# Routed feed-forward on one core: the order of the groups' two layers, and two shared regions for the sorted rows

## The edit

The order of the stages becomes (0, 1), (0, 3), (1, 1), (0, 5), (1, 3), (1, 5), where a pair is (layer, group): a group's second layer runs ahead of the first layer of the next group but one. The second gathers of tiles 2 to 4 come ahead of the first gathers of group 5. The three DRAM buffers for sorted rows become two regions of 19 pairs each, used by turns; from the third stage on, GpSimd's first scatter of a stage waits until the last pair of the stage two before has been turned. 38 pairs are cleared in place of 53. The small buffers for the routing (`z`, `top`, `marked`) hold 2 + 9 tiles in place of 2 x 9. The orders of all five engines are written anew; the filler products go from 114 to 125.

The diff, cut to its core; of TensorE's order the end before, and two stretches after, are shown:

```diff
 
 GROUPS = (("D", 2), ("S", 7), ("D", 2), ("S", 9), ("D", 2), ("S", 8), ("D", 2))
 
-STAGES = ((0, 1), (0, 3), (0, 5), (1, 1), (1, 3), (1, 5))
+STAGES = ((0, 1), (0, 3), (1, 1), (0, 5), (1, 3), (1, 5))
 
 
 
 MEETS = """
-G2 G3 G4 G5 G6 G7 G8 G11 G12 G13 G14 G15 G16 G17 G18 G19 G22 G23 G24 G25 G26 G27 G28 G29 F2 F3 F4 F5 F6 F7 F8
+G2 G3 G4 G5 G6 G7 G8 G11 G12 G13 G14 G15 G16 G17 G18 G19 F2 F3 F4 G22 G23 G24 G25 G26 G27 G28 G29 F5 F6 F7 F8
 F11 F12 F13 F14 F15 F16 F17 F18 F19 F22 F23 F24 F25 F26 F27 F28 F29
 """.split()
...
@@ -67,8 +67,13 @@
     C3_RING = 8
     XT_RING, IN_RING, OUT_RING, MET_RING, H_RING, W_RING = 3, 3, 2, 3, 3, 2
     PAIRS = {q: ((TOPK * P * SIZE[q] + L * (P - 1)) // P + 1) // 2 for q in SORTED}
+
+    REGION = {stage: n % 2 for n, stage in enumerate(STAGES)}
+    ROOM = [max(PAIRS[q] for n, (_, q) in enumerate(STAGES) if n % 2 == region) for region in range(2)]
+
+    HALF = [max(SIZE[0::2]), max(SIZE[1::2])]
     MOST = 4 * ((max(PAIRS.values()) + 1) // 2)
-    CLEARS = {q: -(-n // CLEAR) for q, n in PAIRS.items()}
+    CLEARS = [-(-n // CLEAR) for n in ROOM]
     ROUTES = R * L
     ZP = ROUTES + SC
     VP = D + ROUTES
...
@@ -121,8 +126,8 @@
 
     x_rows = x.rearrange("b (n p) d -> p (b n) d", p=P)
     out_rows = out.rearrange("b (n p) d -> p (b n) d", p=P)
-
-    sorted_in = {q: nc.dram_tensor(f"sorted_in{q}", (2 * PAIRS[q] * P, D), F32, kind="Internal").ap() for q in SORTED}
+    sorted_in = [nc.dram_tensor(f"sorted_in{region}", (2 * ROOM[region] * P, D), F32, kind="Internal").ap()
+                 for region in range(2)]
     sorted_out = {(layer, q): nc.dram_tensor(f"sorted_out{layer}_{q}", (2 * PAIRS[q] * P, D), F32,
                                              kind="Internal").ap() for layer in range(2) for q in SORTED}
 
...
@@ -363,15 +368,15 @@
                 src = (w1_t, w2_t)[c // (L // 2)].rearrange("(k p) n -> p k n", p=P)[:, :, pair_cols(c % (L // 2))]
                 sp.dma_start(wstage[:, n, :, :], src).then_inc(w_in[n], 16)
 
-            def cl(q, part):
-
-                pairs = min(CLEAR, PAIRS[q] - part * CLEAR)
-                rows = sorted_in[q][2 * part * CLEAR * P:2 * (part * CLEAR + pairs) * P, :]
+            def cl(region, part):
+
+                pairs = min(CLEAR, ROOM[region] - part * CLEAR)
+                rows = sorted_in[region][2 * part * CLEAR * P:2 * (part * CLEAR + pairs) * P, :]
                 if part == 0:
                     sp.wait_ge(zeros_ready, 1)
                 sp.dma_start(rows.rearrange("(p n) d -> p n d", p=P),
                              zeros.rearrange("p (a d) -> p a d", a=1).to_broadcast([P, 2 * pairs, D])
-                             ).then_inc(cleared[q], 16)
+                             ).then_inc(cleared[region], 16)
 
             def ld(k):
                 layer, q, j = PAIR[k]
@@ -384,7 +389,7 @@
                         sp.wait_ge(sent2[place], 48 * ((end - place) // H_RING + 1))
                 if k >= IN_RING:
                     sp.wait_ge(done["tb"], count("tb", k - IN_RING))
-                src = sorted_in[q][2 * j * P:2 * (j + 1) * P, :]
+                src = sorted_in[REGION[layer, q]][2 * j * P:2 * (j + 1) * P, :]
                 sp.dma_start(block_in[:, n, :, :], src.rearrange("(b p) d -> p b d", p=P)
                              ).then_inc(block_loaded[n], 16)
 
...
@@ -484,15 +489,24 @@
                 nc.gpsimd.tensor_tensor(lo, wstage[:, c % W_RING, :, :], hi.bitcast(F32), ALU.subtract
                                         ).then_inc(done["wbP"], 1)
 
+            def region_free(layer, q):
+
+                n = STAGES.index((layer, q))
+                if n < 2:
+                    pool.wait_ge(cleared[n], 16 * CLEARS[n])
+                else:
+                    before_layer, before_q = STAGES[n - 2]
+                    pool.wait_ge(done["tb"], STAGE_AT[before_layer, before_q] + PAIRS[before_q])
+
             def X(t):
                 q, s = GROUP_OF[t], SORTED_TILES.index(t)
                 if t == FIRST[q]:
-                    pool.wait_ge(cleared[q], 16 * CLEARS[q])
+                    region_free(0, q)
                     pool.wait_ge(done["so3"], count("so3", q))
                 pool.wait_ge(done["xc"], count("xc", t))
                 for r in range(TOPK):
                     nc.gpsimd.indirect_dma_start(
-                        out=sorted_in[q], in_=xb[:, t, :], in_offset=None,
+                        out=sorted_in[REGION[0, q]], in_=xb[:, t, :], in_offset=None,
                         out_offset=bass.IndirectOffsetOnAxis(ap=row_at[:, s, 0, r:r + 1], axis=0)
                     ).then_inc(sent1[q], 16)
 
@@ -517,22 +531,24 @@
 
             def Y(t):
                 q, s = GROUP_OF[t], SORTED_TILES.index(t)
+                if t == FIRST[q]:
+                    region_free(1, q)
                 pool.wait_ge(done["ge"], count("ge", t))
                 for r in range(TOPK):
                     nc.gpsimd.indirect_dma_start(
-                        out=sorted_in[q], in_=hid[:, s % H_RING, :], in_offset=None,
+                        out=sorted_in[REGION[1, q]], in_=hid[:, s % H_RING, :], in_offset=None,
                         out_offset=bass.IndirectOffsetOnAxis(ap=row_at[:, s, 1, r:r + 1], axis=0)
                     ).then_inc(sent2[s % H_RING], 16)
 
-            r1(0), r1(1), r2(0), r1(2), r1(3), r2(1), X(2), X(3), X(4), X(5), X(6), X(7), X(8), r2(2), r1(4)
-            r1(5), r2(3), X(11), X(12), X(13), X(14), X(15), X(16), X(17), X(18), X(19), r2(4), r1(6)
-            meet("G", 2), meet("G", 3), meet("G", 4), r2(5), X(22), X(23), X(24), X(25), X(26), X(27)
-            meet("G", 5), X(28), X(29), Y(2), meet("G", 6), Y(3), Y(4), meet("G", 7), meet("G", 8), Y(5), Y(6)
-            meet("G", 11), meet("G", 12), Y(7), meet("G", 13), Y(8), meet("G", 14), Y(11), Y(12), meet("G", 15)
-            meet("G", 16), meet("G", 17), Y(13), meet("G", 18), Y(14), Y(15), Y(16), meet("G", 19)
-            meet("G", 22), Y(17), Y(18), Y(19), r2(6), meet("G", 23), meet("G", 24), meet("G", 25), Y(22)
-            meet("G", 26), Y(23), meet("G", 27), Y(24), meet("G", 28), meet("G", 29), Y(25), Y(26), Y(27), Y(28)
-            Y(29), meet("F", 2), meet("F", 3), meet("F", 4), meet("F", 5), meet("F", 6), meet("F", 7)
+            r1(0), r1(1), r1(2), r1(3), r2(0), r2(1), X(2), X(3), X(4), X(5), X(6), X(7), X(8), r2(2), r1(4)
+            r1(5), r2(3), X(11), X(12), X(13), X(14), X(15), X(16), X(17), X(18), X(19), r1(6), r2(4)
+            meet("G", 2), meet("G", 3), meet("G", 4), Y(2), meet("G", 5), meet("G", 6), meet("G", 7), Y(3), Y(4)
+            Y(5), r2(5), meet("G", 8), Y(6), Y(7), Y(8), X(22), X(23), X(24), X(25), meet("G", 11)
+            meet("G", 12), meet("G", 13), X(26), X(27), X(28), r2(6), meet("G", 14), X(29), meet("G", 15)
+            meet("G", 16), Y(11), Y(12), Y(13), meet("G", 17), Y(14), meet("G", 18), Y(15), meet("G", 19), Y(16)
+            Y(17), Y(18), Y(19), meet("F", 2), meet("F", 3), meet("F", 4), meet("G", 22), meet("G", 23)
+            meet("G", 24), meet("G", 25), Y(22), meet("G", 26), Y(23), meet("G", 27), Y(24), meet("G", 28)
+            meet("G", 29), Y(25), Y(26), Y(27), Y(28), Y(29), meet("F", 5), meet("F", 6), meet("F", 7)
             meet("F", 8), meet("F", 11), meet("F", 12), meet("F", 13), meet("F", 14), meet("F", 15)
             meet("F", 16), meet("F", 17), meet("F", 18), meet("F", 19), meet("F", 22), meet("F", 23)
             meet("F", 24), meet("F", 25), meet("F", 26), meet("F", 27), meet("F", 28), meet("F", 29)
...
@@ -669,8 +685,8 @@
                 s, use = SORTED_TILES.index(t), met_at["G", t]
                 act.wait_ge(done["c2"], count("c2", t))
                 if s == 0:
-                    for q in SORTED:
-                        act.wait_ge(cleared[q], 16 * CLEARS[q])
+                    for region in range(2):
+                        act.wait_ge(cleared[region], 16 * CLEARS[region])
                 elif s >= H_RING:
                     act.wait_ge(sent2[s % H_RING], 48 * (s // H_RING))
                 nc.scalar.activation(hid[:, s % H_RING, :], met[:, use % MET_RING, 0, :],
...
@@ -1351,60 +1367,60 @@
...
-            dense("m1", 6, 3), mu(99), tb(101), dense("m2", 5, 3), mu(100), tb(102), dense("m1", 6, 4), bi(25)
-            dense("m2", 5, 4), mu(101), tb(103), mu(102), dense("m1", 6, 5), tb(104), dT(31), mu(103), tb(105)
-            ct(6, 0), mu(104), bi(30), mu(105), bi(31), dense("m2", 5, 5), bi(26), hT(6), dense("m1", 7, 0)
-            bi(27), dense("m2", 6, 0), dense("m1", 7, 1), dense("m2", 6, 1), dense("m1", 7, 2)
-            dense("m2", 6, 2), dense("m1", 7, 3), dense("m2", 6, 3), bi(28), dense("m1", 7, 4), bi(29)
-            dense("m2", 6, 4), dense("m1", 7, 5), dense("m2", 6, 5), hT(7), dense("m2", 7, 0), dense("m2", 7, 1)
-            dense("m2", 7, 2), dense("m2", 7, 3), dense("m2", 7, 4), dense("m2", 7, 5)
...
```

(130 more changed lines are left out.)

230 lines of the change are left out of this document (60 added, 170 removed).

## What the kernel has to compute

```python
x = x + tanh(g_xattn) * attention(layernorm(x), ctx, ctx, mask)        # 4 x 1024 x 256
xf = layernorm(x).reshape(4096, 256)
xa = xf @ P_w.T
C1, C2, C3 = (route(xa, U) for U in (U1, U2, U3))    # softmax over the top 3 of 12, else 0
h = gelu(sum(C1[:, e:e+1] * (xf @ W1[e].T) for e in range(12)))
y = sum(C2[:, e:e+1] * (h @ W2[e].T) for e in range(12)) + C3 @ b2
x = x + tanh(g_ffn) * y
```

## Where the time went without the edit

| | |
|---|---|
| time, median of 3 runs | 497.95 us (496.93 to 498.86) |
| the profiled execution | 498.14 us, span 496.0 us |
| TensorE busy | 454.3 us, 92% of the span |
| VectorE, ScalarE busy | 355.2 us (72%), 234.5 us (47%) |
| GpSimd busy | 306.0 us, 62% |
| DMA | 129.31 MB, mean 261 GB/s |
| mean granted TensorE clock | 0.978 |
| chain that ended last | PE 57%, DMA 15%, POOL 7%, DVE 7%, issue 6% |

### Profiler output for the unedited kernel

How to read it: one execution, slowest core, us unless ns; L and a number is a source line. 1 busy time by engine, 2 the same in 40 slices (tenths; PEclk the granted TensorE clock), 3 DMA queues, 4 the chain that set the end, 5 groups by cost and what they waited for, 6 DMA issues and landing times.

```text
span 496.0 us, 10457 instructions
## 1 busy us (share of the span) xinstructions
PE 454.3 (92%) x2925; PEld 387.0 (78%) x2925; DVE 355.2 (72%) x1257; ACT 234.5 (47%) x643; POOL 306.0 (62%) x336
## 2 busy tenths in 40 slices
PE   5989997999789899999998999999999998999983
PEld 3667876878677788889987988889899887887662
DVE  4889997999689779545654565656546657787985
ACT  1358345865578645354454535437544343224000
POOL 3130676057753577777776777777777756666772
PEclk9999999899899989999999999999999998999988
DMA  6879998799895976789788878888987887886466
GB/s 208 285 224 342 352 302 277 231 296 338 284 330 167 367 250 227 250 278 290 238 297 260 258 255 250 268 244 283 299 273 245 240 247 238 244 268 197 117 195 213
DMA packets 108278, 129.31 MB, mean 261 GB/s; under 512 B 14649, under 2 KB 95937, under 8 KB 108225
## 3 DMA queue, kind: packets, MB, share of 16 engines
q1 hardware_dynamic: 94400, 90.88, 57.2%
q0 software_dynamic: 13824, 37.77, 24.4%
HBM read 63.85 MB, written 64.75 MB: 259 GB/s over the span
## 4 chain that ended last, share of the span: by engine, by line
PE 57%; DMA 15%; POOL 7%; DVE 7%; issue 6%; ACT 3%; SPq 3%; POOLq 0%; ACTq 0%; DVEq 0%
PE prod_ps L1164 9%; PE turn_ps L1160 8%; PE prod_ps L1165 8%; PE prod_ps L1166 8%; DMA sorted_out<-blocks 7%; PE ring_ps L1164 6%; PE ring_ps L1166 6%; PE ring_ps L1165 6%; POOL sorted_in L494 4%; POOL met L513 3%; DMA blocks<-sorted_in 3%; DMA met<-sorted_out,row_at 2%; DMA xb<-in_x 2%; PE att_ps L1244 2%; DVE xb L1046 2%
## 5 line engine op out<-in xcount | busy, mean ns | idle before, releaser
L513 POOL DMA_INDIRECT met<-sorted_out,row_at x144 | 138.7, 963 | 61.6 <-issue 40.5
L1164 PE MATMUL prod_ps<-w_hi,block_hi 128*128 x424 | 127.1, 300 | 7.7 <-ACT blocks L657 4.3
L1027 DVE TENSOR_TENSOR block_lo<-turn_ps,block_hi 128x512 fp32r<-128x512 f32 x106 | 73.0, 688 | 81.6 <-ACT block_hi L649 81.5
L1165 PE MATMUL prod_ps<-w_lo,block_hi 128*128 x424 | 119.4, 282 | 0.0
L1166 PE MATMUL prod_ps<-w_hi,block_lo 128*128 x424 | 119.2, 281 | 0.0
L649 ACT ACTIVATE block_hi<-turn_ps 128x512 fp32r<-128x512 f32 x106 | 63.2, 596 | 94.6 <-PE turn_ps L1160 94.4
L1164 PEld LDWEIGHTS prod_ps<-w_hi,block_hi 128*128 128x128 f32 x424 | 81.3, 192 | 14.7 <-issue 12.2
L657 ACT ACTIVATE blocks<-prod_ps 128x512 f32<-128x512 f32 x106 | 62.7, 597 | 57.1 <-DMA sorted_out<-blocks 32.9
L494 POOL DMA_INDIRECT sorted_in<-xb,row_at x72 | 73.7, 1024 | 23.9 <-issue 22.9
L522 POOL DMA_INDIRECT sorted_in<-hid,row_at x72 | 71.0, 987 | 24.1 <-issue 20.4
L1165 PEld LDWEIGHTS prod_ps<-w_lo,block_hi 128*128 128x128 f32 x424 | 81.6, 192 | 1.4
(11 more groups left out here) (174 smaller groups left out, 760.7 us busy)
## 6 DMA issues: line engine op xcount, KB each, us to landing
blocks<-sorted_in SPq DMA_DIRECT2D x106, 256.0 KB, 4.1
sorted_out<-blocks SPq DMA_DIRECT2D x106, 256.0 KB, 3.7
sorted_in<-hid SPq DMA_DIRECT2D x9, 1280.0 KB, 6.9
met<-in_w_t SPq DMA_DIRECT2D x12, 512.0 KB, 5.2
xt<-in_x_turned SPq DMA_DIRECT2D x32, 128.0 KB
out<-xb SPq DMA_DIRECT2D x32, 128.0 KB, 3.4
met<-sorted_out,row_at POOLq DMA_INDIRECT x144, 4.3
maskb<-in_mask SPq DMA_DIRECT2D x32, 38.5 KB
```

What stands on the lines that cost most here:

```text
L513: nc.gpsimd.indirect_dma_start(out=met[:, n, r, :], out_offset=None, in_=sorted_out[layer, q], in_offset=bass.IndirectOffsetOnAxis(ap=row_ ...
L1027: nc.vector.tensor_tensor(block_lo[:, k % 2, :, :, :], turn_ps[:, :].rearrange("p (b k t) -> p b k t", b=2, k=KD), block_hi[:, k % 2, :, : ...
L1164: nc.tensor.matmul(dst, a_hi[:, k, :], w_hi[:, k, cols], start=k == 0, stop=False)
L1165: nc.tensor.matmul(dst, a_hi[:, k, :], w_lo[:, k, cols], start=False, stop=False)
```

## On the chip

The edit cost 0.79% of the run time.

The changed kernel took 501.2 us at the median (496.04 to 506.67, 20 runs), the kernel before 498.17 us beside it (492.51 to 503.25, 20 runs). The ratio is 1.0079, with a 95% interval of 1.0053 to 1.0104: 3 to 4 us slower, where 5 us faster was forecast.

What follows compares the result with a forecast made beforehand. TensorE and GpSimd were taken to bound the kernel, its end following the last store by about 39 us. Counting 4 us idle time won, 1.4 us for a dense product and about 0.5 us for fillers, it put 498 - 5 = 493 us, range 485 to 502.

Steps and rivals of the forecast that it cites:

- the last store of a pair plus the 24 gathers of the last group: Tail: the end, 496.0 us, is that store plus about 39 us; the gathers stay, only the store's time can move.
- 4 us of TensorE's idle time won: Of TensorE's 21.5 us idle from 50 to 450 us, 4 us won by GpSimd doing second-layer moves before 200 us.
- The dense product behind the last pair: One dense product, six passes of 0.23 us or 1.4 us, moves behind the last pair.
- The fillers: Filler products on TensorE: about 0.5 us taken off for 11 more of them.
- Fewer clears "mostly off the path": Clearing falls from 53 to 38 pairs, 3.9 MB or 14 us at 283 GB/s, mostly off the path.
- The strongest way to slower: Last group's 48 gathers and returns (60 us) must fit under one TensorE stage; late, TensorE waits 10 us: 506 us; slower overall 0.25.

## Review

### Why the prediction was wrong

The forecast was 493 us, 5 us faster than the 498 us before; the kernel became 3 to 4 us slower (ratio 1.0079, 1.0053 to 1.0104).

**The main cause that was found, a term that the sum did not have: the place of the block buffers in SBUF, the on-chip memory.** The change made three small routing buffers smaller, and so moved everything declared behind them, the high and low parts of the blocks that TensorE loads as weights among it, from byte 212160 of a partition to 208672. From then on the products of the pairs started 0.1197 us apart, not 0.1151 us, with the same difference where the granted clock was 1.00 in both, while dense products and transposes kept their pace. In the changed kernel's trace this is 5.0 us of TensorE's time ahead of the last store, and it shows in no wait. The effect on the pace was shown both ways: with only the sizes of those buffers put back, the new order ran its products 0.1154 us apart; with only those sizes changed, the old order ran them 0.1198 us apart. The Trainium skill, "SBUF — State Buffer", section "Operand start alignment", says that an operand must start at a multiple of its element size, and that its rule is about legality, not speed. All addresses here are lawful by it.

**How much of the lost time this is, is shown only in part.** The new order with its buffers back was at 1.0014 of the kernel before (0.9975 to 1.0054) where the changed kernel, on the same chip, was at 1.0070 (1.0021 to 1.0120), and the old order with the buffers moved was at 1.0041 (1.0004 to 1.0079). Compared directly, the two kernels in the new order differ by 1.4 us, with a ratio of 0.997 (0.994 to 1.001) that doesn't exclude zero. So the placement costs some 1 to 3 us, not the whole 5 us of TensorE's time. The last pair's products ended at 455.8 us in the one profiled execution and at 452.1 us in the other, which is more, but single executions scatter by several us.

**What the time also hides: the clock.** In the runs of one kernel on one chip, a mean granted clock higher by 0.01 went with a time shorter by about 4 us, which is much of the scatter. Both kernels in the new order had 0.988 in the mean, and the kernel before on that chip 0.980. By that rate, an estimate from all runs on that chip, at one clock the changed kernel would be 4.4 us slower than the kernel before, the one with its buffers back still 3.2 us, and the old order with the buffers moved 2.2 us (standard errors near 0.8 us). The order as redrawn would then cost time of its own, which its higher clock gave back. This is no experiment: the clock also follows what the kernel does, and what in the order raised it was not tried.

**What bounds the kernel was read rightly.** The forecast put the end at the last store of a pair plus the 24 gathers of the last group, about 39 us. The first of these gathers moved from 456.88 to 462.25 us, the end from 496.0 to 499.7 us. What follows that store took 37.5 us instead of 39.1, a gain of 1.6 us that the sum did not have.

**The step that failed for the order: 4 us of TensorE's idle time won.** From 50 to 450 us TensorE was idle for 20.5 us instead of 21.5, so 1.0 us was won, and 1.8 us with the buffers back (19.7 us). The term rested on GpSimd doing the first group's second-layer moves before 200 us in addition to what it did there. It did them instead: 94 instructions between 50 and 200 us against 93, since the last group's first scatter moved from 174.77 to 216.70 us. The first gather did not move forward either: it started at 157.59 us before and at 159.17 us after, then held by the last low half of the weights, as this line of the changed kernel's GpSimd timeline shows (the gather buffer is the weights' staging buffer too):

```profile
159.17 1.04 POOL L527 DMA_INDIRECT met<-sorted_out,row_at  x1 [5.03 <-DVE w_lo L838]
```

The wait of TensorE for sorted rows did fall, from 4.9 to 1.3 us, but two of the attention's waits (for `z` and `zx`) grew from 2.6 to 8.1 us, and were 6.7 us with the buffers back, so this is the order's doing. Counted up to the last pair, with each instruction at the median step that its kind has in the kernel before, the changed kernel's TensorE had 2.1 us more of work (2.4 us of fillers and 1.2 us of bias products more, 1.4 us of dense product less), 5.0 us more for the slower products of the pairs, and 1.6 us less of everything else, waits and slow clock together. With the buffers back the three are 2.1, 0.4 and -2.4 us. So even at the old addresses the order gained nothing: what it won in waits and clock it spent on work, and the forecast gain of 5 us was missing (ratio 1.0014).

**The dense product behind the last pair** was right at 1.4 us, and the bias products moved the other way (1.2 us) were missed. **The fillers** were put at 0.5 us, and 11 more took 2.4 us of TensorE's time. Without ten of them the kernel took 501.78 us (1.0041, 1.0001 to 1.0082), no clear gain; ahead of the first pair's products the granted clock then stood at 0.50, against 0.75 with them, so they may have paid for part of their cost.

**Fewer clears "mostly off the path"** did not hold for this order, on the side that helps it. With a third buffer and its four clears put back among the block loads, the kernel took 508.85 us (1.0173, 1.0125 to 1.0221): the DMA share reached 0.98 between 100 and 150 us, the granted clock there fell from 0.97 to 0.90, and the pairs fell back by 10 us. Other places for these clears were not tried, so what the order is worth without the two shared regions stays open.

**The strongest way to slower did not happen.** The last group's gathers and returns under one stage of TensorE were forecast to risk 10 us; TensorE waited 1.3 us for sorted rows in all, and GpSimd 1.0 us for a region.

What stays open: why moving the old order's buffers by 32 bytes, which slowed its products to 0.1181 us, left its time as it was (0.9976, 0.9933 to 1.0019), what property of the address decides the pace, and how the lost 3 to 4 us divide between the addresses and the order.

### What to carry to other kernels

Where a change alters the size of any on-chip buffer, check the place of all that are declared behind it, and compare the distance between the starts of the most frequent instruction in the two traces before reading waits; a loss of 4% in each step of it shows in no wait and no busy share. Where two kernels differ by less than 1%, compare the mean granted clock of their runs too: here, by the estimate above, it hid a loss of some 3 us. Before an order is redrawn, keep the addresses fixed by leaving the freed part unused, so that the order is measured alone. And where an engine is idle early, ask what holds its next instruction there (here a shared staging buffer) before counting its idle time as room.

### What the runs showed of the hardware

The step between two products of 256 columns of float32r, whose weights are 128 x 128, changed with the place of the buffers that hold the loaded parts and of those around them, at the same clock. By the first byte of the high parts in a partition:

| first byte | remainder by 64 | order | step, us |
|---|---|---|---|
| 212160 | 0 | before | 0.1151 |
| 212160 | 0 | new | 0.1154 |
| 208704 | 0 | new | 0.1169 |
| 212192 | 32 | before | 0.1181 |
| 208672 | 32 | new | 0.1197 |
| 208672 | 32 | before | 0.1198 |

In these pairs of kernels a start 32 bytes off a multiple of 64 went with some 0.003 us more a step, 2.5%; the two ranges differ by another 0.0015 to 0.0018 us. The step is the same to 0.0003 us in either order and on different chips. Products of 512 columns (0.230 to 0.233 us), whose loaded parts moved too, did not show it. Other buffers move with the high parts (the low parts, the gather buffers, the blocks), so it isn't shown which of them sets the step.

The mean granted clock of a run goes with its time: over the runs of a kernel on one chip, 0.01 more went with about 4 us less of some 500 us (137 runs on two chips, each chip giving 4.1 us, with a standard error of 0.5).
